# Variance in one piece, value weights centred later, the low-rank part accumulated on TensorE, x1 kept without its mean

## The edit

For lane 0 the first variance is computed over all four tiles at once, with one root, and lane 0's sum of x and the bias (`xb`) moves from GpSimd to VectorE, with the mean of x taken out. For lane 1, ScalarE takes the mean out of `xb`. The feed-forward weight and the bias get a 129th column (minus the mean), so that x1 comes without its mean, with that mean in its last column. The squares of x1 are summed on ScalarE (`ss_ret`) and stand in for `var_ret`, and the copy `x1c` is gone. The low-rank product and the centred int4 weight are accumulated in one PSUM bank, with the low-rank factor centred on 16 partitions. The value weights are centred after x1 of lane 0, and the matmul that centres the four projections is split in two. The bias moves from the first load into the masks', which moves from ScalarE's queue to SyncE's. The first matmul of each routed feed-forward is split in two halves by tokens. The orders of the steps and the places and numbers of the warm-up matmuls change (33 in all before, 38 after).

```diff
-WARM = (7, 5, 1)
-WARM_STEPS = {("carry", A, 0): 1, ("gturn", A, 0): 3, ("hturn", A, 0): 6, ("gturn", B, 0): 5,
-              ("up0", B, 0): 1, ("hturn", B, 1): 1, ("up0", B, 1): 3}
+WARM = (8, 4, 2)
+WARM_STEPS = {("turn", A, 0): 4, ("qk", A, 0): 1, ("gturn", A, 0): 4, ("ffn2", A, 0): 1,
+              ("hturn", A, 0): 7, ("up0", A, 0): 1, ("hturn", A, 1): 1, ("qk", B, 0): 2,
+              ("gturn", B, 0): 2, ("up0", B, 1): 1}
 STEPS = {
-    "vector": ("x1 var_ret q k gate mask0 mask1 heads roots t2 norm0 norm1 x2 x3 h srep rank weigh x4",
+    "vector": ("x1 q k gate mask0 mask1 heads roots t2 norm0 norm1 x2 x3 h srep rank weigh x4",
-    "scalar": ("xt_ret v tanh qt kt um centre1 y centre2 gt xt_f2 ss_mod xt_mod act0 act1 tanh_w act2 act3 base",
+    "scalar": ("spread xt_ret ss_ret v tanh qt kt um centre1 y centre2 gt xt_f2 ss_mod xt_mod act0 act1 tanh_w act2 act3 base",
-    "gpsimd": ("xb root_f1 root_ret x1c um_sum gw gb late x2b root_f2 root_mod scales",
+    "gpsimd": ("xb root_f1 root_ret um_sum gw gb late x2b root_f2 root_mod scales",
 TURNS_TAKEN = {
-    "tensor": ("00100101010000100011010110100110110000101010100000001010111011011101101010001111"
-               "1011011100000001010000111111111111"),
-    "vector": "0010001100110000011001101011101001010101010011000011110010111011110011",
-    "scalar": "0100000011011110001010010010010001011110010111011110010000100011111111",
-    "gpsimd": "00110001001101110001101001011001001111",
+    "tensor": ("00100100100001100010110110100110110000010100010001000101111110011111010010001111"
+               "0111011100000001010000111111111111"),
+    "vector": "01000100110000011001101011010010110101100011000011110010111010111011",
+    "scalar": "00011000001110011110001010001000100101011010110111011110010000100011111111",
+    "gpsimd": "001100100101110001011001011001001111",
...
-            nc.tensor.transpose(bank(1, 0, 0, P), peaks[:], ident).then_inc(s["peaks_t"], 1)
-            pe.wait_ge(s["lora_in"], 16)
-            nc.tensor.matmul(bank(1, 1, 0, P), fab_s[:, 0:P], fab_s[:, P:2 * P], start=True, stop=True).then_inc(s["lora"], 1)
-            warm_up(WARM[1])
+            nc.tensor.transpose(bank(1, 0, 0, P), amax[:, 0:1].to_broadcast((P, P)), ident).then_inc(s["peaks_t"], 1)
+            pe.wait_ge(s["lora"], 1)
+            nc.tensor.matmul(bank(1, 3, 0, P), fab_s[:, 0:P], fab_s[:, P:2 * P], start=True, stop=False)
+            warm_up(WARM[1], 0, 3)
             pe.wait_ge(s["w_raw"], 1)
-            nc.tensor.matmul(bank(1, 3, 0, P), cen, w_ffn[:], start=True, stop=True).then_inc(s["cen_ffn"], 1)
+            nc.tensor.matmul(bank(1, 3, 0, P), cen, w_ffn[:, 0:P], start=False, stop=True).then_inc(s["cen_ffn"], 1)
...
+            def spread(b):
+                wait(act, "mean", b, 1)
+                wait(act, "xb", b, 1)
+                for j in range(NT):
+                    nc.scalar.activation(xb[b][:, j, 0:P], xb[b][:, j, 0:P], ACT.Identity, bias=mv[b][:, 0, j:j + 1]) \
+                        .then_inc(s["xc", b], 1)
...
-            nc.scalar.activation(w_ffn[:], bank(1, 3, 0, P), ACT.Copy, scale=0.5).then_inc(s["w_ffn"], 1)
+            centre(w_ffn[:], bank(1, 3, 0, P), "w_ffn", 0.5, -0.5 / P)
+            act.wait_ge(s["mask_in"], 16)
+            centre(bias_c[:], bias_b, "w_bias", 0.5, -0.5 / P)
...
                 elif step == "ss_ret":
+                    act.wait_ge(s["const"], 4)
                     for j in range(NT):
-                        square(b, x4, j, ve_ret, "ve_ret", "x", NT + j + 1)
+                        square(b, (x1, x4)[blk], j, ve_ret, "ve_ret", "x", NT * blk + j + 1)
...
-                    nc.gpsimd.tensor_tensor(xb[b][:], xin[b][:], tiles_of(bias_b), ALU.add).then_inc(s["xb", b], 1)
-                elif step == "root_f1" and b == 0:
-                    pool.wait_ge(s["ve_first"], 1)
-                    nc.gpsimd.tensor_tensor(rstd[b][:, 0:2], ve[b][:, 0:2], mhalf[:, 0:2], ALU.pow).then_inc(s["rstd_first"], 1)
-                    wait(pool, "ve", b, 1)
-                    nc.gpsimd.tensor_tensor(rstd[b][:, 2:4], ve[b][:, 2:4], mhalf[:, 0:2], ALU.pow).then_inc(s["rstd", b], 1)
+                    nc.gpsimd.tensor_tensor(xb[b][:, :, 0:P], xin[b][:], tiles_of(bias_c[:, 0:P]), ALU.add).then_inc(s["xb", b], 1)
...
-                elif step == "x1c":
-                    wait(pool, "mean", b, 1)
-                    wait(pool, "x", b, NT)
-                    nc.gpsimd.tensor_tensor(x1c[b][:, :, 0:P], x1[b][:], x1c[b][:, :, P:W].to_broadcast((P, NT, P)), ALU.add) \
-                        .then_inc(s["x1c", b], 1)
...
+            def spread_mean(b):
+                total = mv[b][:, 0, :]
+                dve.wait_ge(s["w_bias"], 1)
+                nc.vector.tensor_scalar(xb[b][:, :, P:W], total.rearrange("p (j a) -> p j a", a=1), -0.5, bias_c[:, P:W],
+                                        ALU.mult, ALU.add)
+                nc.vector.tensor_scalar(total, total, -0.5, None, ALU.mult).then_inc(s["mean", b], 1)
+                if b == 0:
+                    wait(dve, "mean", b, 1)
...
-            nc.vector.tensor_copy(peaks[:], amax[:, 0:1].to_broadcast((P, P))).then_inc(s["peaks"], 1)
+            dve.wait_ge(s["lora_in"], 16)
+            ordered(nc.vector.tensor_reduce(amax[0:E0, 3:4], fab_s[:, 0:P], AX.X, ALU.add))
+            ordered(nc.vector.tensor_scalar(amax[0:E0, 3:4], amax[0:E0, 3:4], -1.0 / P, None, ALU.mult))
+            nc.vector.tensor_scalar(fab_s[:, 0:P], fab_s[:, 0:P], amax[0:E0, 3:4], None, ALU.add).then_inc(s["lora"], 1)
             dve.wait_ge(s["peaks_t"], 1)
...
-            dve.wait_ge(s["lora"], 1)
-            nc.vector.tensor_tensor(w_ffn[:], w_ffn[:], bank(1, 1, 0, P), ALU.add).then_inc(s["w_raw"], 1)
             wait(dve, "x_in", 0, 16)
-            for half in range(2):
-                for j in range(2 * half, 2 * half + 2):
-                    ins = nc.vector.bn_stats(st6[0][:, j, :], xin[0][:, j, :])
-                ...
-            dve.wait_ge(s["qkvg_in"], 16)
-            wv = w_qkvg[:, 2, :].rearrange("p (h e) -> p h e", h=H0)
-            ...
+            variance(0, xin[0], ve[0], "ve", mean=True)
+            for j in range(NT):
+                ins = nc.vector.scalar_tensor_tensor(xb[0][:, j, 0:P], xin[0][:, j, :], mv[0][:, 0, j:j + 1], bias_c[:, 0:P],
+                                                     ALU.add, ALU.add)
+            ins.then_inc(s["xb", 0], 1)
...
                 if step == "x1":
                     if b > 0:
+                        centre_values()
                         wait(dve, "x_in", b, 16)
-                        variance(b, xin[b], ve[b], "ve")
+                        variance(b, xin[b], ve[b], "ve", mean=True)
...
-                elif step == "var_ret":
-                    wait(dve, "x", b, NT * n)
-                    variance(b, x1[b], ve_ret[b], "ve_ret", mean=True)
```

More of the change, by code:

```diff
@@ L37 @@
 ROOT_P = P ** 0.5
+GATE_SIZE = 0.5 * ROOT_P
 SCORE_SIZE = 0.5 * ROOT_P
@@ L86, in lanes @@
             return [sb(f"{name}{b}", shape, dt) for b in range(LANES)]
[L89 to L92, removed]
+        lead = sb("lead", [P, 3, P])
+        kern_s, cen, ident = (lead[:, n, :] for n in range(3))
+        masks = sb("masks", [P, 2 * P + 2 + H0])
+        bias_b, tri, hm, heads_s = masks[:, 0:P], masks[:, P:2 * P], masks[:, 2 * P:2 * P + 2], masks[:, 2 * P + 2:]
         side = sb("side", [P, SIDE])
@@ L110, in program @@
         vmean = sb("vmean", [P, H0])
-        w_ffn = sb("w_ffn", [P, P])
+        w_ffn = sb("w_ffn", [P, W])
         w_ffn2 = sb("w_ffn2", [P, W])
@@ L130, in program @@
         xtin = lanes("xtin", [P, S])
-        xb = lanes("xb", [P, NT, P])
-        x1 = lanes("x1", [P, NT, P])
-        x1c = lanes("x1c", [P, NT, W])
+        xb = lanes("xb", [P, NT, W])
+        x1 = lanes("x1", [P, NT, W + 1])
         x2 = lanes("x2", [P, NT, W + 1])
@@ L186, in banks @@
             return PS[:, first:first + n * BANK]
-        per_lane = ("x_in xt_in xb ve rstd ffn x ve_ret r_ret turned xt qk_mm v_mm g_mm "
+        per_lane = (
+                    "mean xc "
+                    "x_in xt_in xb ve rstd ffn x ve_ret r_ret turned xt qk_mm v_mm g_mm "
                     "qkr v tanh gate gated tqk qt kt state um um_sum sc msk0 msk1 carry y yt ytok sq t2 gve grstd "
-                    "gy tg gt wo x2 x3 mean x1c h base sums scales "
+                    "gy tg gt wo x2 x3 h base sums scales "
                     "score srep tanh_w row above earlier w up act mod out store").split()
@@ L223, in _ @@
                 load_xt(0)
+                load(masks[:], masks_d, "mask_in")
                 load(w_qkvg[:].rearrange("p a n -> p (a n)"), wqkvg0, "qkvg_in")
@@ L415, in _ @@
                     pe.wait_ge(s["w_ffn"], 1)
[L416 to L422, removed]
+                    tilewise_halves(b, (2, 3), xtin[b][:].rearrange("p (j n) -> p j n", j=NT), w_ffn[:], W, "ffn")
```

(103 more changed lines are left out.)

24 lines of the change are left out of this document (9 added, 15 removed), and 2 rows, old and new, of the table STEPS.

## The program it belongs to

```python
def _layernorm(x, axis=-1, eps=1e-05):
    m = jnp.mean(x, axis=axis, keepdims=True)
    v = jnp.var(x, axis=axis, keepdims=True)
    return (x - m) / jnp.sqrt(v + eps)

def _L0_ffn_ref(x, kernel, bias, a, b):
    scale = jnp.max(jnp.abs(kernel)) / 7.0
    w = jnp.clip(jnp.round(kernel / scale), -8.0, 7.0) * scale
    return x @ w + bias + (x @ a) @ b

def _L0_attn_ref(X, W_Q, W_K, W_V, W_G, W_O, gn_weight, gn_bias):
    Q, K, V = xpos(X @ W_Q), xpos(X @ W_K, downscale=True), X @ W_V      # 8 heads of 16
    scores = (Q @ K.T) * D                                            # causal decay
    Y = scores @ V
    Yn = (Y - mean(Y)) / sqrt(var(Y) + 1e-5) * gn_weight + gn_bias    # per head
    gate = silu(X @ W_G)
    return gate * Yn @ W_O
```

## Baseline

| what | value |
|---|---|
| median of 3 runs | 125.69 us (125.44 to 136.68) |
| the profiled execution: own time, span of its slowest core | 126.25 us, 124.5 us |
| spans of all eight cores | 122.6 to 124.5 us |
| TensorE matmul busy | 109.0 us, 88% of the span, 1700 instructions |
| VectorE busy | 86.6 us, 70%, 278 instructions |
| ScalarE busy | 68.1 us, 55%, 220 instructions |
| GpSimd busy | 50.4 us, 40%, 88 instructions |
| chain that ended last, by engine | TensorE 62%, VectorE 15%, issue 7%, DMA 5%, ScalarE 4%, GpSimd 3% |
| mean granted TensorE clock of the slowest core | 0.986 |

### Profiler output for the unedited kernel

One profiled execution on the slowest core, in us unless ns is written; L12 is line 12 of the kernel. 1 busy time (PEld: TensorE's weight loads), 2 busy tenths in 40 slices (PEclk: granted clock), 3 DMA queues, 4 the chain that ended last, 5 costly groups with the idle time before them and its releaser, 6 DMA issues.

```text
span 124.5 us, 4178 instructions; the slowest of 8 cores (122.6 to 124.5 us)
## 1 busy us (share of the span) xinstructions
PE 109.0 (88%) x1700; PEld 84.7 (68%) x1700; DVE 86.6 (70%) x278; ACT 68.1 (55%) x220; POOL 50.4 (40%) x88
## 2 busy tenths in 40 slices
PE   5974979689877996999999999998879969999990
PEld 2342969577736782679796699896649826994690
DVE  5479869998596359776659709798566398742851
ACT  4000327929993687379557593507662392928510
POOL 4148091299589722035354002574504564050000
PEclk9999999999998699999999999999999999999999
DMA  3999996000000000000000000000000000000022
GB/s 86 202 298 303 294 285 254 0 5 5 8 0 8 0 5 0 0 0 5 0 3 0 0 5 0 5 5 3 0 5 0 5 0 0 5 0 0 3 84 84
DMA packets 2501, 6.12 MB, mean 49 GB/s; under 512 B 289, under 2 KB 1074, under 8 KB 2354
## 3 DMA queue, kind: packets, MB, share of 16 engines
q1 hardware_dynamic: 2306, 5.77, 15.5%
q10 hardware_dynamic: 176, 0.09, 0.4%
HBM read 5.33 MB, written 0.52 MB: 47 GB/s over the span
## 4 chain that ended last, share of the span: by engine, by line
PE 62%; DVE 15%; issue 7%; DMA 5%; ACT 4%; POOL 3%; SPq 0%; DVEq 0%; POOLq 0%
PE ps L385 12%; PE ps L372 12%; PE ps L276 7%; DMA xin<-in_x 5%; PE ps L257 4%; PE ps L266 4%; PE ps L365 3%; PE ps L526 3%; PE ps L341 3%; DVE work L969 2%; PE ps L438 2%; PE ps L501 2%; PE ps L329 2%; PE ps L249 2%; DVE work L958 2%
## 5 line engine op out<-in xcount | busy, mean ns | idle before, releaser
L372 PE MATMUL ps<-xt,mid 128*128 128x512 f32 x32 | 15.6, 600 | 1.6 <-ACT xt L617 1.6
L764 ACT ACTIVATE work<-ps,mid 128x512 f32<-128x512 f32 x16 | 10.8, 692 | 4.4 <-PE ps L372 4.1
L792 POOL TENSOR_TENSOR rstd<-ve,mhalf 128x4 f32<-128x4 f32 x7 | 7.1, 1019 | 14.9 <-ACT sq L644 11.8
L644 ACT ACTIVATE sq<-x 128x129 f32<-128x129 f32 x32 | 9.6, 304 | 5.8 <-DVE x L950 5.5
L617 ACT COPY xt<-ps 128x256 f32<-128x256 f32 x16 | 5.5, 379 | 11.7 <-PE ps L257 11.5
L395 PE MATMUL ps<-ones_b 128*128 128x512 bf16 x33 | 10.3, 433 | 1.6 <-POOL ones_b L806 1.3
L276 PE MATMUL ps<-late,xt 128*128 128x256 f32 (+1 forms) x48 | 9.9, 348 | 0.9 <-ACT vv L666 0.9
L801 POOL TENSOR_TENSOR um<-um 128x96 f32<-128x96 f32 (+1 forms) x4 | 2.0, 490 | 20.6 <-DVE um L1042 14.2
L1139 DVE SCALAR_TENSOR_TENSOR above<-ps,own,mid 128x512 bf16<-128x512 f32 (+3 forms) x16 | 7.8, 548 | 2.6 <-PE ps L564 2.6
L276 PEld LDWEIGHTS ps<-late,xt 128*128 128x128 f32 x48 | 7.8, 190 | 2.3 <-issue 1.6
L372 PEld LDWEIGHTS ps<-xt,mid 128*128 128x128 f32 x32 | 5.4, 190 | 5.4 <-issue 5.4
(11 more groups left out here) (198 smaller groups left out, 272.1 us busy)
## 6 DMA issues: line engine op xcount, KB each, us to landing
rot<-in_rot SPq DMA_DIRECT2D x2, 512.0 KB, 9.6
rot<-in_rot SPq DMA_DIRECT2D x1, 1024.0 KB, 14.8
mid<-in_mid SPq DMA_DIRECT2D x1, 834.0 KB
late<-in_late SPq DMA_DIRECT2D x1, 512.5 KB, 12.7
xin<-in_x SPq DMA_DIRECT2D x2, 256.0 KB, 7.2
xtin<-in_xt SPq DMA_DIRECT2D x2, 256.0 KB, 7.4
out_x<-xin SPq DMA_DIRECT2D x4, 128.0 KB, 1.7
lead<-in_lead SPq DMA_DIRECT2D x1, 256.0 KB, 3.2
```

Of the source, the lines that this page charges most:

```text
L372: nc.tensor.matmul(bank(b, k), w1_s[:, f, :], xt[b][:].rearrange("p j n -> p (j n)"), start=True, stop=True) \
L644: ins = nc.scalar.activation(sq[b][:, j * W:(j + 1) * W], src[b][:, j, 0:W], ACT.Square, accum_out=dst[b][:, j:j + 1])
L764: nc.scalar.activation(hid[b][:, f, :], bank(b, 2 - f % 2), ACT.Gelu_apprx_tanh, bias=b1_s[:, f:f + 1]).then_inc(s["act", b], 1)
L792: nc.gpsimd.tensor_tensor(rstd[b][:], ve[b][:], mhalf[:, 0:NT], ALU.pow).then_inc(s["rstd", b], 1)
```

## Forecast, written ahead of the run

The prediction took VectorE as the bound up to about 26 us and TensorE from 50 us on. Its sum was 125.7 - 2.0 (head) - 0.4 (halves of the first routed matmul) = 123.3 us, range 121.0 to 126.0.

## Timing with the edit

The kernel now needs 1.1% more time.

| what | before | after |
|---|---|---|
| ratio of device times, 95% interval | 1 | 1.0111 [1.006, 1.0162] |
| median of all runs of that comparison | 131.25 us of 6 (125.44 to 137.45) | 127.47 us of 6 (126.96 to 138.54) |
| profiled execution: own time, span of the slowest core | 126.25, 124.5 us | 127.24, 125.5 us |
| VectorE busy | 86.6 us | 84.7 us |
| ScalarE busy | 68.1 us | 71.5 us |

Three of the six runs before and one of the six after were disturbed, which is why the medians of all runs are no guide; the ratio leaves those runs out. The kernel became 1.1% slower, about 1.4 us, where 1.9% faster was forecast. VectorE and GpSimd did lose the work that was taken from them.

The account below looks back on a forecast made before the run.

Parts of the forecast that it names:

- The head: Kernel up to the first mask (25.65 us), taken as VectorE-bound; mask 1.5 to 2.5 us earlier, 2.0 us reaching 50 us.
- something for ScalarE: Lane 0's scores also wait for ScalarE, which gets eight squares of 304 ns, 2.4 us, and four subtractions of the mean.
- x1 of lane 1 at 15.4 us instead of 16.63: In the head, lane 1's x1 no longer waits for its delayed root: a gain of 1.2 us.
- the sum of x and bias on VectorE: At the very start, xb adds 1.1 us on VectorE, against about 1.3 us of work that goes.
- the centred bias that ScalarE makes behind the centred weight: At the very start, the 129th column costs 0.6 us more on ScalarE.
- a small operation of 0.81 us: At the very start, it goes with a copy and an addition, about 1.3 us; net of added work, close to nothing.
- The new order: Order of steps: given no cost of its own, only that the granted clock could move either way, about 1 us.
- The rival with ScalarE as the bound: In the head, squares and mean's subtraction delay both lanes, plus a second low-clock stretch: 128.3 us; slower by over 2%: 0.09.
- Another 0.4 us from the halves of the first routed matmul: At the first routed matmul, the halves need not wait for the second copy: 0.4 us gained.
- only what the head hands on to 50 us can move the end: From 50 us on TensorE is the bound, so only head gains handed on to 50 us, 2.0 us expected, shorten the end.
- The low clock: Granted clock of 0.73 between 40 and 45 us can move either way with the new order, about 1 us.

Follow-up runs that it names:

- both edits: Changed kernel with GpSimd's lane 1 sum of x and bias waiting for VectorE's lane 0 sum, and TensorE's old order around the first scores: 124.63 us, ratio 0.9897.

## Afterwards

### Why the prediction was wrong

The prediction said 123.3 us, a gain of 2.4 us. Measured were 1.1% more than before [1.006, 1.0162]. **The main cause of the outcome is that the change's own placement of work cost more than the work that it took away was worth:** TensorE's new order around the first scores cost 1.4% (with the old order put back the kernel took 0.9972 of the time before instead of 1.0111), and VectorE's sum of x and bias, held up by GpSimd, cost 1.0% (with GpSimd's sum made to wait for it, 1.0013). With both mended the kernel took 0.9897 [0.9858, 0.9935] of the time before: without these two losses the rest of the change gains about 1%.

- **The head was taken as bound by VectorE up to the first mask, and the time that it saves there, less something for ScalarE, as handed on: the mask 1.5 to 2.5 us earlier, and 2.0 us at 50 us.** This step failed first. VectorE did run without a gap to the mask at 25.65 us, but TensorE's scores, which the mask also needs, ended there only at 25.5 us (24.30 + 1.20), and 0.15 us ahead of the mask on every other core too. Behind VectorE's queue stood another chain with 0.15 us to spare. Taken out of the kernel before by itself, lane 1's statistics freed VectorE by 1.3 us and left it idle for 1.27 us at the same place; the kernel gained 0.3%, and its interval includes none. In the changed kernel VectorE waited 3.11 us there, and the mask came at 26.75 us, 1.1 us later than before. Even with both losses mended, the median of the eight cores in the profiled execution has its first routed input 0.5 us earlier than before (45.7 against 46.1 us), not 2.0.
- **"x1 of lane 1 at 15.4 us instead of 16.63."** It started at 16.14 us on the slowest core. The term that was mis-sized is the sum of x and bias on VectorE: 1.1 us forecast, 2.15 measured, because one of four operations took 1.35 instead of 0.35 us. With GpSimd out of the way x1 of lane 1 started at 14.8 to 15.4 us on all cores, as forecast. The wait of 0.58 us before the sum, for the centred bias that ScalarE makes behind the centred weight, was in the forecast with 0.6 us.
- **The basis of the head was one unlucky core.** The profiled core before had its x at 7.6 us and a small operation of 0.81 us, which took 0.16 us on six other cores and 0.43 on one. The forecast counted that operation as work that goes. It was itself VectorE held up by a sum of GpSimd, the loss that the change then made on seven cores. The core's x1 of lane 1 at 16.63 us was the latest of the eight; the earliest was at 15.15. On core 7 the changed kernel has it 0.9 us later (15.30 to 16.21), not half a microsecond earlier.
- **The new order was taken as neutral.** It was not, because TensorE, by the traces, ran out of instructions inside the scores: a pause of 0.28 to 0.94 us on seven cores, which ended 1.24 to 1.49 us behind the landing of a late 16 KB packet of instructions. The one core without it took 122.6 us, and five others, also without a low stretch of the clock in the head, 123.4 to 124.4. With the queries and keys of lane 1 moved back alone, the pause was gone on all cores and the ratio 1.002; with the values moved as well it was 0.9972. The second step isn't shown to be worth anything: the intervals overlap, and the median span of the cores was 122.6 us in both.
- **The rival with ScalarE as the bound** did not happen either. The slower time had another cause: with the squares of x1 left out the kernel still took 1.0101 [1.0042, 1.0159].
- **"Another 0.4 us from the halves of the first routed matmul"** fits in size. From the first routed input of lane 0 to its first matmul core 7 took 1.81 us before (45.72 to 47.53) and 1.41 after (47.36 to 48.77), a warm-up included. No run takes the halves out alone, so their worth in the kernel's time isn't shown.
- **That only what the head hands on to 50 us can move the end** held for the loss. Core 0, at full clock in both kernels up to 120 us, was 1.6 us late at the first mask, 1.8 at the first routed input and 1.3 at its last sums. So what lies behind 50 us gave back 0.5 us, where the forecast had 0.4.
- **The low clock** was forecast as able to move by 1 us. It moved, from 32 to 43 us on three cores before to 24 to 30 us on two after, where TensorE's work was some 1.6 us longer by it (16 matmul records took 3.61 us on one of them, against 2.05 at full clock). It isn't the cause of the loss: over the runs that the ratios count, the mean of the cores' median span was 124.0 us for the changed kernel (5 runs), 124.1 without the squares, and 122.9 us for the kernel before (26 runs), so the ordinary core lost as well.

VectorE's hold-up fits what the Trainium skill states ("SBUF — State Buffer", "Who interferes with whom"): "A DVE instruction with two SBUF inputs contends with a GpSimd instruction that reads SBUF", and the contention is an exclusive lock. The trace agrees: an operation with x and bias from SBUF took 1.35 us beside a GpSimd operation of that length, and 0.35 us alone; x1's sums, which take one input from PSUM, stayed at 1.13 us for four beside GpSimd's sum when that was held back to 10.56 us.

### What to carry to other kernels

Before pricing work that leaves a busy engine, look up when the other inputs of its next customer are ready: the gain ends at the second-latest of them, here 0.15 us away. Read the base from several cores, since the profiled one may be late for a reason of its own. When an operation with two SBUF inputs moves to VectorE, look at what GpSimd does in that microsecond. Treat a new order of TensorE's steps as a cost to be measured by itself, because it can outweigh all the arithmetic that the change removes. When TensorE stands still inside a block without waits, look up when the last packet of instructions landed.

### What the runs showed of the hardware

- An elementwise operation of 0.35 us on VectorE took 1.24 to 1.39 us on seven cores, where GpSimd added two tensors from SBUF beside it. GpSimd's own operation took 1.26 to 1.43 us then, and 1.26 to 1.27 with VectorE out of the way. The one that waits loses a microsecond, the other hardly notices. Not every operation of GpSimd does it: before, VectorE's operation with two SBUF inputs at 9.82 us kept its 0.16 us beside GpSimd's power of 128x2 from 9.47 to 10.20 us.
- TensorE stood still inside the scores' matmuls without waits, behind the 44th of 64 records on every core that did so: seven cores after (0.28 to 0.94 us), six without the squares, three with GpSimd's sum held back (and 0.08 us on a fourth), and none of those that could be read with either old order of the queries and keys. It went on 1.24 to 1.49 us behind the landing of a 16 KB packet in the queue of instructions, which had started at 21.4 us or later on the cores that stood still for over 0.2 us. Where that packet started by 21.0 us, there was no pause beyond the 0.08 us. The Trainium skill says ("Runtime: NRT & Kernel Launch", "Instruction fetch mechanics") that instructions are fetched in blocks of 16 KiB, and that the cost of a new block is mostly hidden. The size agrees (the queue has 13 packets for 0.21 MB); here the fetch was hidden on one core of the changed kernel and not on seven. What delays the packet is open, and no run moves it alone.
- A stretch at 1.2 instead of 2.4 GHz (granted clock 0.50), some 4 us long, came at most once per core between 20 and 50 us, in different places. In the changed kernel it was at 24 to 30 us on two cores, where TensorE had just been idle for 0.92 and then 0.83 or 0.91 us. With both edits it was at 30 to 36 us on all eight, where TensorE had just been idle for 0.80 to 0.90 us. Other cores with the same gaps kept the full clock (0.92 and 0.94 us on core 0 of the changed kernel), so these runs don't tell what decides. The kernel with both edits has its gain in spite of that stretch.
